# Keys on partitions in the first attention layer: a pass of its own for row maxima, sums of exponentials on GpSimd, values in one stretch

**Profiler page.** How to read it: one execution, slowest core, us unless ns; L and a number is a source line. 1 busy time by engine, 2 the same in 40 slices (tenths; PEclk the granted TensorE clock), 3 DMA queues, 4 the chain that set the end, 5 groups by cost and what they waited for, 6 DMA issues and landing times. The chain is left out here.

```text
span 3021.7 us, 49011 instructions
## 1 busy us (share of the span) xinstructions
PE 2942.0 (97%) x16896; PEld 2203.2 (73%) x16896; DVE 1886.3 (62%) x2891; ACT 1288.3 (43%) x2251; POOL 270.3 (9%) x517
## 2 busy tenths in 40 slices
PE   6999999999999999999999999999997999999999
PEld 5766866776677667767766776677666888888887
DVE  5677377647755774677377647755776555655555
ACT  2554255335524551554155335524553233333323
POOL 0011011101110110011011101110110000000000
PEclk9999999999999999999999999999998999999999
DMA  5542554274336435642554274336434322222332
GB/s 188 172 98 78 189 144 94 80 218 109 76 106 209 98 70 164 172 97 78 185 146 95 78 218 110 77 106 210 99 69 143 94 72 77 75 78 73 94 94 69
DMA packets 268256, 355.26 MB, mean 118 GB/s; under 512 B 157728, under 2 KB 158496, under 8 KB 268064
## 3 DMA queue, kind: packets, MB, share of 16 engines
q1 hardware_dynamic: 251680, 319.24, 36.6%
q0 software_dynamic: 16384, 33.59, 4.9%
HBM read 195.44 MB, written 117.44 MB: 104 GB/s over the span
## 5 line engine op out<-in xcount | busy, mean ns | idle before, releaser
L434 DVE TENSOR_REDUCE neg_max<-ps 128x1 f32<-128x1024 f32 x512 | 624.1, 1219 | 68.6 <-PE ps L581 68.6
L280 ACT ACTIVATE pr<-ps,neg_max 128x1024 f32<-128x1024 f32 x512 | 569.3, 1112 | 22.2 <-DVE neg_max L434 22.2
L292 ACT ACTIVATE pt<-ps 128x512 f32<-128x512 f32 x512 | 306.5, 599 | 626.6 <-PE ps L588 626.6
L588 PEld LDWEIGHTS ps<-ident,pr 128*128 128x128 f32 x4096 | 445.8, 141 | 156.4 <-issue 95.4
L588 PE MATMUL ps<-ident,pr 128*128 128x128 f32 x4096 | 552.1, 278 | 7.9 <-ACT pr L280 7.9
L601 PE MATMUL ps<-pt,v_sb 128*64 128x256 f32 x4096 | 549.7, 391 | 0.0
L473 DVE COPY pt<-ps 128x512 f32<-128x512 f32 x512 | 352.9, 689 | 280.8 <-PE ps L588 280.8
L581 PE MATMUL ps<-k_hh,q_st 128*128 128x512 f32 x1024 | 446.3, 436 | 0.0
L601 PEld LDWEIGHTS ps<-pt,v_sb 128*64 128x64 f32 x4096 | 250.4, 136 | 254.0 <-issue 176.4
L581 PE MATMUL ps<-k_ll,q_st 128*128 128x512 f32 x1024 | 401.7, 392 | 0.0
L260 POOL DMA_DIRECT2D ho_hi<-o_stage x256 | 132.7, 518 | 1986.2 <-DVE o_stage L455 1840.0
(11 more groups left out here) (110 smaller groups left out, 3805.2 us busy)
## 6 DMA issues: line engine op xcount, KB each, us to landing
k_hh<-k_hi_scratch SPq DMA_DIRECT2D x128, 256.0 KB, 4.9
k_ll<-k_lo_scratch SPq DMA_DIRECT2D x128, 256.0 KB, 5.8
xb<-x SPq DMA_DIRECT2D x36, 512.0 KB, 8.4
x_res<-x_scratch SPq DMA_DIRECT2D x66, 256.0 KB, 3.2
v_scratch<-v_stage SPq DMA_DIRECT2D x64, 256.0 KB, 2.8
q_hi_scratch<-qk_stage_hi SPq DMA_DIRECT2D x64, 256.0 KB, 2.1
q_lo_scratch<-qk_stage_lo SPq DMA_DIRECT2D x64, 256.0 KB, 2.4
v_sb<-v_scratch SPq DMA_DIRECT2D x64, 256.0 KB, 2.9
```

Of the source, the lines that this page charges most:

```text
L280: nc.scalar.activation(pr[:, t % 2, :], ps[:, S_BANK + 2 * (t % 2):S_BANK + 2 * (t % 2) + 2, :].rearrange("p a n -> p (a n)"), ACT.Exp, bi ...
L292: nc.scalar.activation(pt[:, (i // UNIT) % 2, 0:4, (i % UNIT) * P:(i % UNIT + 1) * P], ps[:, T_BANK, :].rearrange("p (k q) -> p k q", k=4) ...
L434: nc.vector.tensor_reduce(neg_max[:, t % 4:t % 4 + 1], ps[:, S_BANK + 2 * (t % 2):S_BANK + 2 * (t % 2) + 2, :].rearrange("p a n -> p (a n) ...
L588: last = nc.tensor.transpose(ps[:, T_BANK + j, k * P:(k + 1) * P], pr[:, t % 2, (4 * j + k) * P:(4 * j + k + 1) * P], ident[:])
```

**Starting point.**

| what | before |
|---|---|
| time, median of 3 | 3027.48 us |
| span of the profiled execution | 3021.7 us |
| TensorE (PE) busy | 2942.0 us, 97% |
| weight loads (PEld) busy | 2203.2 us, 73% |
| VectorE (DVE) busy | 1886.3 us, 62% |
| ScalarE (ACT) busy | 1288.3 us, 43% |
| GpSimd (POOL) busy | 270.3 us, 9% |
| row maxima, 128x1024, VectorE L434 | x512, 1219 ns each |
| copies of transposed exponentials, VectorE L473 | x512, 689 ns each |
| same copies, ScalarE L292 | x512, 599 ns each |
| one subtraction of 128x2048 on GpSimd, L264 | 4532 ns |
| mean granted clock of TensorE | 0.996 of 2.4 GHz |

**Computes.**

```python
def _L0_conv_ref(x, gn_scale, gn_bias, qkv_w, qkv_b, proj_w, proj_b):      # x: (8, 512, 32, 32)
    h = group_norm(x, gn_scale, gn_bias)                                   # 32 groups
    qkv = jnp.einsum('oc,bcn->bon', qkv_w, h.reshape(B, C, N)) + qkv_b[None, :, None]
    q, k, v = jnp.split(qkv, 3, axis=1)                                    # each (B, 8 heads, 64, 1024)
    attn = jnp.einsum('bhcn,bhcm->bhnm', q * scale, k)
    attn = jax.nn.softmax(attn, axis=-1)
    out = jnp.einsum('bhnm,bhcm->bhcn', attn, v).reshape(B, C, N)
    out = jnp.einsum('oc,bcn->bon', proj_w, out) + proj_b[None, :, None]
    return x + out.reshape(B, C, H, W)
# layer 1: one head, 64 query/key channels, 512 value channels, out = gamma * attention + x
```

**Change tried.**

- The score product is made twice. One pass, with queries on partitions, serves the row maxima only; each half row of 512 keys is reduced by itself. The other has keys on partitions (`scores_turned`), so that its exponentials are already in the layout that the value product wants. No transposes are left.
- The negated row maximum becomes one more row of the product: it is turned by a VectorE transpose of a 32-wide block, spread by four small DMAs into row 64 of `q_lx`, and meets a row of ones in `k_hx`. Both passes have the products hi*hi and lo*hi stacked in one matmul and hi*lo in a second one of 64 (65) rows.
- The exponential has no bias and no row sum. GpSimd adds the eight tiles of exponentials of a head, and TensorE sums that over partitions with a matrix of ones (fp32).
- `pt` holds one head (8 tiles of 128x1024) and has one buffer. The value product of a head comes in one stretch after its last tile of scores, with 512 columns instead of 256. The row maximum pass of head h+1 is interleaved with the turned pass of head h; that of head 0 lies in the query and key stage.
- The loads of head h+2 are issued once the last turned tile of head h is ready, after the shift DMAs of head h+1 on the same queue. SyncE also moves the head outputs.
- Staging buffers lie in free parts of `pt`; the query and key stage uses six PSUM banks.

The core of the diff, new functions whole; bodies that were only removed are left out:

```diff
+def sum_bank(h):
+    return O_BANK if h == HEADS - 1 else 0
...
-        q_st = sb("q_st", [P, 2, N], F32R)
-        k_hh = sb("k_hh", [P, 2, N], F32R)
-        k_ll = sb("k_ll", [P, 2, N], F32R)
+        q_hh = sb("q_hh", [P, 2, N], F32R)
+        k_st = sb("k_st", [P, 2, N], F32R)
+        q_lx = sb("q_lx", [P, 2, N], F32R)
+        k_hx = sb("k_hx", [P, 2, N], F32R)
         v_sb = sb("v_sb", [P, 2, KT, HD])
-        pt = sb("pt", [P, 2, KT, UNIT * P])
-        pr = sb("pr", [P, 2, N])
-        qk_stage = [sb(f"qk_stage_{p}", [P, 2, BANK], F32R) for p in ("hi", "lo")]
-        v_stage = sb("v_stage", [P, 2, BANK])
+        pt = sb("pt", [P, KT, N])
+        acc = sb("acc", [P, 2, N])
         xb = sb("xb", [P, KC, N])
-        o_stage = sb("o_stage", [P, 2, 2, UQ], F32R)
-        r_rep = sb("r_rep", [P, 2, P])
-        r_bc = sb("r_bc", [P, 2, UQ])
-        ident = sb("ident", [P, P])
+        o_stage = sb("o_stage", [P, 2, BANK], F32R)
+        r_bc = sb("r_bc", [P, BANK])
+        ones = sb("ones", [P, HD])
+        half_max = sb("half_max", [P, QT, 2])
+        shift = sb("shift", [P, 32], F32R)
+        shift_t = sb("shift_t", [P, 32])
         bv_row = sb("bv_row", [P, C])
         par = sb("par", [P, 8 + 3 * KC])
-        neg_max = sb("neg_max", [P, 4])
...
-        raw = pt[:].rearrange("p a k n -> p (a k n)")
+        tiles_free = sem("tiles_free")
+        raw = pt[:].rearrange("p k n -> p (k n)")
...
+        def qk_bank(i):
+            return 2 + i % 6
+        def early_scores(i):
+            return (6, 7) if i == 13 else (i - 7,) if 7 <= i < 13 else ()
...
+                def load_head(head, loads):
+                    e, rows = head % 2, slice(head * HD, (head + 1) * HD)
                     lo, hi = slice(0, HD), slice(HD, P)
+                    for n in loads:
+                        dst, src = ((q_hh[lo, e, :], q_dram[0]), (q_hh[hi, e, :], q_dram[0]),
+                                    (k_st[lo, e, :], k_dram[0]), (k_st[hi, e, :], k_dram[1]),
+                                    (q_lx[lo, e, :], q_dram[1]), (k_hx[lo, e, :], k_dram[0]))[n]
+                        sp.dma_start(dst.bitcast(F32), src[rows, :]).then_inc(qk_loaded[e], 16)
+                def load_v(head):
+                    sp.dma_start(v_sb[:, head % 2, :, :], v_dram[head].rearrange("(t p) d -> p t d", p=P)
+                                 ).then_inc(v_loaded[head % 2], 16)
+                def spread_shift(b, head):
+                    sp.wait_ge(shift_ready, b * HEADS + head + 1)
+                    row = q_lx[HD:HD + 1, head % 2, :].bitcast(F32).rearrange("p (t q i) -> p t q i", q=4, i=32)
+                    for quad in range(4):
+                        sp.dma_start(row[:, :, quad, :], shift_t[quad * 32:quad * 32 + QT, :]).then_inc(shift_in[head % 2], 16)
+                def move_out(b, head):
+                    sp.wait_ge(o_done, b * HEADS + head + 1)
+                    pair, e = head // 2, head % 2
+                    for part in range(2):
+                        for c in range(2):
+                            dst = ho[part][e * HD:(e + 1) * HD, pair, c * BANK:(c + 1) * BANK]
+                            sp.dma_start(dst.bitcast(F32), o_stage[c * HD:(c + 1) * HD, part, :].bitcast(F32)).then_inc(o_moved, 16)
                 with sp.Fori(0, B) as b:
                     for i in range(V_ITEMS):
...
                         sp.wait_ge(qk_lo_done, b * QK_ITEMS + i + 1)
                         for part in range(2):
                             sp.dma_start(dst[part][pair * P:(pair + 1) * P, half * BANK:(half + 1) * BANK],
...
+                                         qk_stage[part][:, i % 2, :]).then_inc(qk_stored[i % 2], 16)
+                        if i == 4:
+                            for slot in range(2):
+                                sp.wait_ge(qk_stored[slot], b * 16 * QK_ITEMS + 64)
+                            load_head(0, range(4))
+                        if i == 5:
+                            load_head(0, range(4, 6))
+                            for slot in range(2):
+                                sp.wait_ge(v_stored[slot], v_count)
+                            load_v(0)
+                            load_v(1)
+                        if i == 8:
+                            load_head(1, range(3))
+                        if i == 9:
+                            load_head(1, range(3, 6))
+                        if i == QK_ITEMS - 2:
+                            spread_shift(b, 0)
                     h_count = sp.to_reg(b * SPLITS + SPLITS)
...
+                    for h in range(HEADS):
+                        if h < HEADS - 1:
+                            spread_shift(b, h + 1)
+                        if h < HEADS - 2:
+                            sp.wait_ge(st_ready, b * HEADS * KT + (h + 1) * KT)
+                            load_head(h + 2, range(6))
+                        if h >= 1:
+                            move_out(b, h - 1)
+                        if h < HEADS - 2:
+                            sp.wait_ge(pv_ready, b * HEADS + h + 1)
+                            load_v(h + 2)
+                    sp.wait_ge(pv_ready, b * HEADS + HEADS)
+                    sp.wait_ge(acc_done, b * HEADS * ADDS + HEADS * ADDS)
                     sp.dma_start(res.rearrange("p j n -> p (j n)").rearrange("p (k n) -> p k n", k=KC), x_tiles(b)).then_inc(xr_in, 16)
+                    move_out(b, HEADS - 1)
                     for j in range(PJ_ITEMS):
                         o, half = j // 2, j % 2
                         sp.wait_ge(pj_done, b * PJ_ITEMS + j + 1)
                         sp.dma_start(x1_dram[b, o * P:(o + 1) * P, half * BANK:(half + 1) * BANK],
...
+                    for h in range(HEADS):
+                        sums = acc[:, h % 2, :]
+                        for j in range(1, KT):
+                            if j == 1 and h >= 2:
+                                pool.wait_ge(sum_ready, b * HEADS + h - 1)
+                            pool.wait_ge(exp_done, b * HEADS * KT + h * KT + j + 1)
+                            if j > 1:
+                                pool.wait_ge(acc_done, b * HEADS * ADDS + h * ADDS + j - 1)
+                            nc.gpsimd.tensor_tensor(sums, pt[:, 0, :] if j == 1 else sums, pt[:, j, :], ALU.add).then_inc(acc_done, 1)
             @block.scalar
...
+                def exp(b, h, t):
+                    if h == 0:
+                        if t == 5:
+                            for slot in range(2):
+                                act.wait_ge(v_stored[slot], b * 8 * V_ITEMS + 8 * V_ITEMS)
+                        if t == 6:
+                            for slot in range(2):
+                                act.wait_ge(qk_stored[slot], b * 16 * QK_ITEMS + 16 * QK_ITEMS)
+                    else:
+                        if t == 0:
+                            act.wait_ge(pv_ready, b * HEADS + h)
+                        act.wait_ge(acc_done, b * HEADS * ADDS + (h - 1) * ADDS + max(t, 1))
+                    act.wait_ge(st_ready, b * HEADS * KT + h * KT + t + 1)
+                    bank = ST_BANK + 2 * (t % 2)
+                    nc.scalar.activation(pt[:, t, :], ps[:, bank:bank + 2, :].rearrange("p a n -> p (a n)"), ACT.Exp
+                                         ).then_inc(exp_done, 1)
+                def output_hi(b, h):
+                    if h >= 1:
+                        act.wait_ge(o_moved, b * HEADS * 64 + h * 64)
+                    act.wait_ge(o_scaled, b * HEADS + h + 1)
...
+                    for i in range(QK_ITEMS):
                         qk_hi(b, i)
+                    for h in range(HEADS):
+                        for t in range(KT):
+                            exp(b, h, t)
...
+                def row_max(b, h, t):
+                    for half in range(HALVES):
+                        dve.wait_ge(s_ready, b * HEADS * 2 * QT + (h * QT + t) * 2 + half + 1)
+                        nc.vector.tensor_reduce(half_max[:, t, half:half + 1], ps[:, half, :], AX_X, ALU.max, negate=True
+                                                ).then_inc(max_done, 1)
+                def shifts(b, h):
+                    dve.wait_ge(max_done, b * HEADS * 2 * QT + (h + 1) * 2 * QT)
+                    nc.vector.tensor_tensor(shift[:, 0:QT], half_max[:, :, 0], half_max[:, :, 1], ALU.min).then_inc(shift_done, 1)
+                    dve.wait_ge(shift_done, b * HEADS + h + 1)
+                    nc.vector.transpose(shift_t[:], shift[:].bitcast(F32)).then_inc(shift_ready, 1)
+                def output(b, h):
+                    dve.wait_ge(sum_ready, b * HEADS + h + 1)
+                    nc.vector.reciprocal(r_bc[:], ps[:, sum_bank(h), :]).then_inc(inv_done, 1)
+                    dve.wait_ge(inv_done, b * HEADS + h + 1)
+                    o = ps[:, O_BANK + h % 2, :]
+                    nc.vector.tensor_tensor(o, o, r_bc[:], ALU.mult).then_inc(o_scaled, 1)
+                    dve.wait_ge(o_hi_done, b * HEADS + h + 1)
```

(144 more changed lines are left out.)

228 lines of the change are left out of this document (23 added, 205 removed).

**Effect.** Change in run time: +47.2%.

The changed kernel takes 4457.16 us (median of 4 runs, 4444.52 to 4462.78) against 3026.98 us before: 1.472 times as long, 95% interval 1.469 to 1.474. That is 1430 us more, where 93 us more were forecast; the range ended at 3175 us.

What follows compares the result with a forecast made beforehand. TensorE was taken to set the time in layer 0's attention: 3027 - 56 (saving) + 144 (late loads) + 20 (last heads) = 3135 us, shaded to 3120 us. Range 3020 to 3175 us, 8 in 10.

Steps and rivals of the forecast that it cites:

- late loads: Layer 0 head changes: query and key loads land 11.4 us after the last turned scores; TensorE waits 3 us, 48 times, +144 us.
- The price of a score matmul: Layer 0 attention: consecutive 512-column score matmuls start 0.23 us apart, so 64 of them take 14.9 us a head.
- the saving of 56 us: Layer 0 attention: a head takes 23.3 us on TensorE, 0.9 us less than before, over 64 heads -56 us.
- GpSimd's adds fit inside a head: Layer 0 attention: GpSimd's adds, like VectorE's maxima, should fit inside a head; no time added.
- Values in one stretch: Value product in layer 0: 3.67 us for half a head, so 7.3 us for a head.
- sums: Sums across partitions on TensorE in layer 0: four records of the same kind as values, about 0.9 us a head.
- the last head: Last head of a batch: turned scores at 0.93 us a tile wait for the 1.11 us exponential; +2.5 us, eight times +20 us.
- The strongest rival in the forecast: Layer 0 head changes: the six loads land within 8.3 us, giving about 2990 us; chance of faster 0.17.

**Why the prediction was wrong.**

The main cause of the extra 1430 us is that two things act together: products of 64 rows between products of 128 and 65 rows, and a wait of TensorE for loads at most changes of heads. Each costs time by itself, and together they work through TensorE's clock: it falls with a wait, and with the 64-row products it stays down. Giving the 64-row product one row more (a row of zeros) took the kernel from 4457 to 3640 us; leaving out the loads of heads 2 to 7 took it to 3681 us; both together to 3185 us. So the 64-row products alone cost 496 us (3681 to 3185), the late loads alone 455 us (3640 to 3185), the two together 321 us more than that, and 158 us remain with neither. The 321 us go with the clock: half clock in layer 0 adds up to 2014 us with both, to 621 and 474 us with one of them, and to 188 us with neither.

- **The price of a score matmul failed.** The forecast let the 64 score matmuls of a head start 0.23 us apart, 14.9 us in all. This step carried the sum and was read off a kernel whose score products all had 128 rows. In the changed kernel it held for the pass with keys on partitions (65 rows) and failed for the row maximum pass: 0.41 to 0.43 us around each 64-row product at full clock. A tile of both passes took 2.66 us and not 1.87, which for 512 tiles is about 405 us at full clock, an estimate. In the kernel before, with only the second score product cut to 64 rows, gaps of the same size appeared and cost 297 us. The Trainium skill, "TensorEngine Tiling (Array Packing)", Tiling Modes, Key Properties, states that a change of tiling mode drains TensorE, and lists 64-row tiles as a mode. The traces fit that, with 0.2 us a change, but no row names the mode. With 65 rows the gaps were gone.
- **The clock was taken as constant, and was not.** The forecast took the distances between starts from a kernel whose clock was 0.996 on average, and priced a wait only by its length. In the changed kernel a wait of 6.8 us brought the clock to half (1.2 GHz) for 44.4 us, and it need not be so long: 45 of the 50 longest stretches of half clock (34 to 45 us each) follow waits of 1.6 to 3.2 us. With 65 rows half clock ended within about 7 us of work. In layer 0 that is 68 stretches of 29.6 us (2014 us) against 80 of 7.8 us (621 us). The closest pair of runs are the two without late loads, at the wait for a shift at the start of each image: with 64 rows 2.2 us of waiting were followed by 34 to 38 us of half clock, with 65 rows 2.7 to 2.8 us by at most 7 us. The 64-row products did not lower the clock themselves: the kernel before with 64-row products stayed at 0.996. The Trainium skill, "TensorE: Matmul & The Clock Gate", HAM oscillation, describes a kernel that waits for DMA at every tile, whose clock falls in each wait so that the next tile starts slowly; the trace agrees, with half clock after the waits above. Whether the gaps of 0.2 us or the 64-row products between them prolong half clock stays open, as every run changed both at once.
- **What the clock cost, as an estimate.** A tile took 4.60 us at half clock and 2.66 us at full. TensorE was busy for some 1970 us of the 2014 us of half clock, so about 830 us would have been saved at full clock. This, 405 us of gaps and 229 us of waits that the kernel before did not have make 1464 us; less the saving of 56 us that was forecast they come near the measured 1430 us. By this estimate the clock is the largest part, and the forecast had no term for it.
- **The late loads were named, with too small a size, and their total came out near the forecast by luck.** The forecast was that six loads behind four small shift DMAs (the transfers that spread the negated row maxima) land 11.4 us after the last turned scores, 3 us too late; 48 times that is 144 us. (Its own terms, some 9 us and four issues of 0.48 us, add to 10.9 us.) The direction was right, and without late loads the kernel with 65 rows was 455 us faster. The waits of the 48 head changes in the changed kernel add up to some 129 us, but only because most heads ran at half clock, which hides part of the lateness. At full clock the loads landed after 14.9 us and the wait was 7 us. The missing parts are in the queue's timeline: the minimum that makes the shift waits for a GpSimd add (2.23 instead of 0.24 us), the four shift issues take 2.75 us and not 1.9, and the last load lands 6.2 us after its issue and not 5.8. With the loads ahead of the shift DMAs the wait fell to about 1.7 us and the kernel, at 65 rows, from 3640 to 3287 us.
- **That GpSimd's adds fit inside a head was right in time and wrong in effect.** Seven adds of 2.37 us do fit into a head. But VectorE's small operations in SBUF and its scaling of x were slow beside them. With six of the seven adds made 2 columns wide, the shift minimum went from 1928 to 167 ns, a 9.4 us wait for a reciprocal at the end of each image vanished, and 99 us went with it. The Trainium skill, "SBUF — State Buffer", Who interferes with whom, says that VectorE and GpSimd share one pair of SBUF ports, which one instruction holds to its end, and that a VectorE instruction with two SBUF inputs contends with a reading GpSimd one; the 2.2 us beside 0.16 us agree.
- **Values in one stretch, sums, and the last head held.** Values of a head took 7.04 us (7.3 forecast), sums 0.9 us, and in the last head the turned scores went at 1.16 us a tile behind the exponential. With 65 rows, without the loads of heads 2 to 7 and with narrow adds the kernel takes 3086 us, 60 us above the kernel before. 74 us of waits that the forecast did not have stand in it, at the start of each image (42 us for loads, 22 us for a shift, 10 us for a row maximum), and 119 us of half clock. That the forecast saving of 56 us is there and is eaten by these is argued from this sum; no run measured it alone.

The strongest rival in the forecast, that the loads land in time, would not have made the kernel faster either: without those loads it took 3681 us.

**What to carry to other kernels.**

Read the row counts of neighbouring matmuls before pricing them: a distance between starts measured on 128-row products holds for 65 rows, but not where 64 and 128 rows alternate; padding by a row of zeros gave 817 us here. Price a wait on TensorE by its length and by what the clock does after it: in these runs most waits of 2 to 3 us were followed by 34 us and more of half clock where 64-row products came next, and by at most 7 us where none did. Judge a wait by a run in which the rest is at full clock, as a slow clock hides lateness. On a queue, put the large transfers that the next stretch waits for ahead of small ones, and look up what makes the small ones late.

**What the runs showed of the hardware that was not expected.**

- A 64-row fp32r product between longer ones adds about 0.2 us at full clock on either side (0.43 against 0.23 us from start to start), in both kernels; where the kind of product changes anyway it added 0.09 us. Products of 65 and 97 rows added nothing.
- Granted clock after a wait: half for 34 to 45 us with 64-row products in the work, after waits of 1.6 to 3.2 us as after 6.8 us; back within about 7 us of work without them. The same 64-row products left it at 0.996 in a kernel without such waits.
- A GpSimd add of 128x1024 fp32 held up VectorE operations of 2 and 8 columns with two SBUF operands to 2.2 us (0.16 us otherwise), a copy of 32 columns to 2.1 us (0.18 us otherwise), and slowed the scaling of 128x1024 from 0.81 to 1.27 us, while reductions from PSUM kept their 0.69 us.
- A reciprocal of 128x512 from PSUM took 3.3 us on VectorE; a reduction of the same size took 0.69 us.
